# A ScalarE wait on a ring of exponentials is left out of an attention layer

## The edit

In `exp`, the wait for `o_ps` ahead of the exponentials of an even quarter is no longer issued; the wait for `s_ps` stays. Nothing else is changed: the ring, its order and every other engine's program are the same.

```diff
             def exp(self, a, b, h, k):
                 n = (b * H + h) * T + k
                 at = b * HT + h // HJ, h % HJ, k
-                if k == 0 or k == 2:
-                    last = max(self.freed[at], self.freed[at[0], at[1], k + 1])
-                    if last:
-                        a.wait_ge(self.o_ps, self.base["o_ps"] + last)
                 a.wait_ge(self.s_ps, self.base["s_ps"] + n + 1)
                 a.activation(self.ring[:, self.slot[at], :], psS[:, n % self.NB, :], ACT.Exp).then_inc(self.s_exp, 1)
```

## The program it belongs to

```python
def _L0_xcond_ref(query, key, value, tau, delta, Wq, bq, Wk, bk, Wv, bv, Wo, bo):
    q = _split_heads(query @ Wq.T + bq)
    k = _split_heads(key @ Wk.T + bk)
    v = _split_heads(value @ Wv.T + bv)
    scores = jnp.einsum('bhqd,bhkd->bhqk', q, k)
    scores = scores * tau[:, :, None, None] + delta[:, None, None, :]
    scores = scores / jnp.sqrt(jnp.asarray(DK, scores.dtype))
    p_attn = jax.nn.softmax(scores, axis=-1)
    x = jnp.einsum('bhqk,bhkd->bhqd', p_attn, v)
    x = x.transpose(0, 2, 1, 3).reshape(query.shape[0], -1, H * DK)
    return x @ Wo.T + bo

x = x + _L0_xcond_ref(_layernorm(x), ctx_1024, ctx_1024, condB_tau[:, None], fside_BxS2_0, ...)
...  # quantized FFN, windowed attention, top-two experts
x = x + _L2_xcond_ref(_layernorm(x), ctx_1024, ctx_1024, condB_tau[:, None], fside_BxS2_0, ...)
x = x + _L2_ffn_ref(_layernorm(x), L2_ffn_g_info, ...)  # grouped self-attention
...  # windowed attention, top-one experts
```

## Where the time went without the edit

| | |
|---|---|
| median of three runs | 3699.12 us |
| the profiled execution's own time | 3694.9 us |
| its span in the trace | 3693.1 us |
| TensorE matmul busy | 3005.1 us (81%) |
| VectorE busy | 2176.9 us (59%) |
| ScalarE busy | 1654.8 us (45%) |
| GpSimd busy | 741.5 us (20%) |
| exponentials, line 752 | 1536, 875.0 us |

### One profiled run, no edit

The page is one execution under the profiler, slowest core; times in us unless marked ns, Lnnn a source line. Parts: engine busy times, 40 slices in busy tenths (PEclk is TensorE's granted clock), DMA queues, the critical chain, the costliest instruction groups (busy, mean ns, idle before and its releaser), DMA issues.

```text
span 3693.1 us, 45811 instructions
## 1 busy us (share of the span) xinstructions
PE 3005.1 (81%) x14840; PEld 1578.2 (43%) x14841; DVE 2176.9 (59%) x4708; ACT 1654.8 (45%) x3038; POOL 741.5 (20%) x984
## 2 busy tenths in 40 slices
PE   5999997791876777559999983589999887798998
PEld 2334332440765545323333323434344336665555
DVE  6777775679443755467787744376666644552223
ACT  2766664467311123236666651346666551221221
POOL 3232210000010543252432101211212101003003
PEclk8999999896877579869999996789999997799999
DMA  4322221013012223343323200122222201322113
GB/s 126 90 76 76 82 70 35 1 63 108 1 49 82 92 85 97 98 102 92 90 79 99 69 24 30 55 76 74 85 59 68 62 10 53 119 88 75 39 40 107
DMA packets 179391, 260.72 MB, mean 71 GB/s; under 512 B 26666, under 2 KB 145747, under 8 KB 178547
## 3 DMA queue, kind: packets, MB, share of 16 engines
q1 hardware_dynamic: 165618, 221.37, 19.9%
q0 software_dynamic: 13568, 36.72, 3.3%
HBM read 169.81 MB, written 87.39 MB: 70 GB/s over the span
## 4 chain that ended last, share of the span: by engine, by line
PE 65%; DVE 14%; ACT 9%; issue 5%; POOL 4%; DMA 2%; SPq 1%; ACTq 0%; DVEq 0%; POOLq 0%
PE psB L620 9%; PE psS L604 8%; PE psB L574 6%; PE psS L2508 4%; PE psB L660 3%; ACT arena L752 3%; DVE arena L981 3%; PE psS L2014 2%; DVE arena L1765 2%; PE psB L2529 2%; PE psS L1259 2%; PE psS L660 2%; PE psS L1541 2%; PE psS L574 1%; ACT arena L789 1%
## 5 line engine op out<-in xcount | busy, mean ns | idle before, releaser
L752 ACT ACTIVATE arena<-psS 128x512 f32<-128x512 f32 x1536 | 875.0, 600 | 602.6 <-PE psS L604 599.2
L981 DVE TENSOR_REDUCE arena<-psB 128x1 f32<-128x512 f32 x1196 | 794.1, 685 | 320.7 <-PE psB L574 311.3
L604 PE MATMUL psS<-arena 103*128 103x512 bf16 x1536 | 592.3, 388 | 39.0 <-ACT arena L752 35.9
L574 PE MATMUL psB<-arena 101*128 101x512 bf16 x1196 | 480.4, 403 | 74.2 <-ACT arena L742 42.2
L620 PE MATMUL psB<-arena 128*32 128x512 f32 x3072 | 414.8, 613 | 4.9 <-ACT arena L752 4.9
L981 DVE TENSOR_REDUCE arena<-psS 128x1 f32<-128x512 f32 x340 | 232.9, 685 | 79.9 <-PE psS L574 77.4
L574 PEld LDWEIGHTS psB<-arena 101*128 101x128 bf16 x1196 | 117.7, 99 | 350.2 <-DVE arena L981 206.1
L604 PEld LDWEIGHTS psS<-arena 103*128 103x128 bf16 x1536 | 150.4, 99 | 234.0 <-ACT arena L752 148.8
L814 POOL TENSOR_TENSOR arena<-arena 128x256 bf16<-128x256 f32 x180 | 112.5, 657 | 583.6 <-ACT arena L789 552.1
L211 POOL TENSOR_TENSOR rstd<-lnA,nhalf 128x4 f32<-128x4 f32 x48 | 49.1, 1022 | 841.8 <-DVE lnA L168 605.0
L2508 PE MATMUL psS<-arena 128*128 x312 | 146.2, 612 | 22.2 <-ACT arena L2606 21.9
(11 more groups left out here) (525 smaller groups left out, 5220.0 us busy)
## 6 DMA issues: line engine op xcount, KB each, us to landing
scr_q<-arena SPq DMA_DIRECT2D x48, 384.0 KB, 2.9
scr_k<-arena SPq DMA_DIRECT2D x48, 384.0 KB, 4.0
arena<-scr_q SPq DMA_DIRECT2D x96, 192.0 KB, 2.9
arena<-scr_q SPq DMA_DIRECT2D x288, 64.0 KB, 2.8
arena<-scr_k SPq DMA_DIRECT2D x96, 192.0 KB, 3.2
arena<-scr_k SPq DMA_DIRECT2D x288, 64.0 KB, 2.9
scr_y<-arena SPq DMA_DIRECT2D x119, 128.0 KB, 1.7
arena<-in_ctxT SPq DMA_DIRECT2D x16, 512.0 KB, 3.9
```

The lines of the kernel that those rows point to most:

```text
L574: pe.matmul(self.MB[m % len(self.MB)], self.QS[0:MAXROW, h, t * P:(t + 1) * P], self.KS[0:MAXROW, h, :], start=True, stop=True).then_inc(s ...
L604: pe.matmul(psS[:, n % self.NB, :], self.KS[0:self.USED, h, k * P:(k + 1) * P], self.QS[0:self.USED, h, :], start=True, stop=True).then_in ...
L752: a.activation(self.ring[:, self.slot[at], :], psS[:, n % self.NB, :], ACT.Exp).then_inc(self.s_exp, 1)
L981: v.tensor_reduce(self.nm[:, t, h:h + 1], self.MB[m % len(self.MB)], AXX, ALU.max, negate=True).then_inc(self.a_max, 1)
```

## Measured

About level: a run takes 0.48% less time than it did.

The kernel with the change takes 3683.65 us (median of nine runs, 3677.27 to 3690.4) against 3700.24 us before (nine runs, 3695.24 to 3707.69). The ratio is 0.9952 with a 95% interval of 0.9939 to 0.9965: 13 to 23 us faster, where 3696 us was forecast with 3685 as the lower end.

What follows compares the result with a forecast made beforehand. TensorE was taken to set the pace, on 65% of the chain that ended last, exponentials 3%. A likeliest gain of 3 us of 3699, from fewer ScalarE wait instructions, gave 3696 us, range 3685 to 3706.

Steps and rivals of the forecast that it cites:

- A gain of 3 us: At the attention exponentials: removing one ScalarE wait per pair most likely gains 3 us of 3699, giving 3696 us.
- up to 11 us more that were doubted: Upper gain at TensorE's waits for exponentials: 180 x 0.06 more = 11 us if all issue time goes too; doubted.
- the direction and the reading of the dependency: Value matmuls are issued ahead of the pair's score tile, so the removed wait cannot end last; likeliest gain 3 us.
- The price of one separate instruction: Ahead of exponentials with two waits: 732 semaphore instructions of 17 ns, 12.4 us in all; 0.02 us each on the chain.
- the 0.06 us of issue around it: Issue time in the chain around the separate instruction, 0.06 us; its full removal was doubted.
- How often it reaches TensorE: TensorE waited for exponentials 261 + 106 times; at most half have the wait, 180 x 0.02 = 4 us.
- a wait which is met while ScalarE works is hidden: Two or three exponentials in a row take 1.08 and 1.70 us without a gap, so a wait met meanwhile costs nothing.
- exponentials which start earlier shift the side work of VectorE and ScalarE: Side work comes later at TensorE's 1.0 to 1.2 us stalls; 20 shifts of 0.6 us would give 3711 us.

## Afterwards

### Why the prediction was wrong

**The result.** A gain of 3 us was forecast, with up to 11 us more that were doubted; measured were 16.6 us (ratio 0.9952, 0.9939 to 0.9965), beyond the lower end of the range, 3685 us. The wait that was left out was indeed never the last to end: the direction and the reading of the dependency held. The price of having it did not.

**The main cause** is the place of the separate semaphore instruction. ScalarE computes the exponentials of score tiles that TensorE makes, four for each head, one for each quarter of the keys. The first and the third of them had two waits, one for a free tile of the ring that they write to and one for the score tile. With two waits written ahead of an exponential, the exponential carried the first, that for the ring, and the second, that for the score tile, became an instruction of its own between the score and the exponential. It delayed each start on an idle ScalarE by 60 ns (478 instead of 418 ns behind the start of the score matmul), and some 160 of these steps reached TensorE in the three attention layers, 160 x 0.06 = 9.6 us, less 22 steps back, mostly in the last of them: 8.3 us. A second part, 5.5 us in the trace, comes from three VectorE operations that these steps moved; it is told below. With both waits kept and only their order turned, the kernel took 3686.94 us against 3700.84, with all 732 separate instructions still there. That is 13.9 of the 16.6 us, and the rest lies within the intervals. So it is where the instruction stands that costs, and not that it is there.

The Trainium skill, "Perfetto Trace Analysis", section "Identifying Dependency Chains", says that an instruction which waits on several engines may have EventSemaphore instructions put ahead of it. The trace agrees: 732 of them stood before the exponentials. The section "DVE / Act Engine Instruction" of the same page of the Trainium skill has an instruction decoded and pushed into a wait queue before its semaphore is met; behind a separate wait this work would come after the score tile, which fits 478 against 418 ns. No run here shows the queue itself.

**Step by step.**

- The price of one separate instruction was taken as its own 17 ns, 0.02 us in the chain, and the 0.06 us of issue around it were not believed: the larger figure was in the trace and was doubted. The 17 ns are the record's length; the delay is 60 ns. It should have been read from starts: exponentials with one wait against those with two. This is the term that was mis-sized.
- How often it reaches TensorE was taken as half of TensorE's 367 waits for an exponential, 180, and only where the delayed exponential is itself the one that TensorE waits for. The number was near the 160 steps found, but by luck. Only 97 of the 367 waits were for an exponential that had the second wait. The other 270 were for the other exponential of a pair, and 266 of these had started right behind the work in front, which handed its delay on. Of the 602 starts on an idle ScalarE, 539 were of the quarters that have the wait. With the ring's wait put on the other quarters there were again 732 separate instructions, and the time was 3687.01 us against 3700.84: they cost little there, as the exponential ahead still runs.
- That a wait which is met while ScalarE works is hidden held, in the same run.
- That exponentials which start earlier shift the side work of VectorE and ScalarE was counted only as a loss, a risk of 0.6 us each. This is the term that was put at nothing on the side of the gain. The chain before held three casts of VectorE of 4.04 to 4.11 us in the second cross-attention, each caught in a run of eight GpSimd operations. 60 ns sooner they took 0.61 to 0.63 us, and TensorE got 1.07 + 0.75 us back at each, 5.5 us in all. Whoever had asked why an operation that takes 0.25 us at the median takes 4.1 three times would have seen that a small shift can pay more than itself.

**How much is due to the casts.** The trace says 5.5 us. With only the 24 waits ahead of the three casts left out, the casts were short, the layer was 5.6 us shorter and the kernel 2.1 us faster by the medians (ratio 0.9991, 0.9982 to 1.0). With all waits but these 24 left out the casts were long, and it was 8.8 us faster, where the turned order gave 13.9 and the change 16.6. That leaves 2 to 8 us by the medians. The mean granted clock differs between the runs, and 0.001 of it went with about 3 us. Compared at the same mean clock, an estimate by a straight line through times and clocks of the runs, the first kernel is 5.8 us faster than before (plus or minus 2.0) and the second 10.0 (2.1), where the turned order gives 15.0 (2.0) and the change 17. So the casts are worth about 5 us of the 17, give or take 2 to 3. With the wait left out in the second cross-attention alone, which has the casts, the kernel took 3694.79 us, in the other two layers alone 3692.31, both against 3700.84; at the same mean clock these are gains of 8.4 and 7.6 us (1.6 and 1.8), so about half of the gain is the one layer's with the casts. The share of the last of the three layers cannot be read from its length in a trace, as the next paragraph tells.

**Why a pair of traces misled** (8.4 us between the profiled executions, 16.6 between the medians): in the last attention layer the granted clock was at its lower level, 1.2 GHz, for 43.8 us in the changed kernel's profiled execution and 31.1 us in that of before, and the same matmuls took TensorE 550.3 instead of 545.1 us. With that layer's code as before it still took 604.9 and 607.1 us in two runs, against 602.3. In all four kernels whose code there lost the delay it took 605.7 to 605.8 us, with the clock low for 43.8 to 43.9 us. Whether the clock is lower there by chance or because of the change stays open.

### What to carry to other kernels

Look which wait an instruction with two waits carries itself: here it was the one written first, and the one written last became an instruction on the path. Write first the wait that ends last, or leave out the one that another covers. Price a wait by the start of what it guards behind what releases it, with and without, and not by the length of its record. Before small shifts are priced, look at the chain for operations far above their own median: they are where 60 ns can turn into microseconds. Where the granted clock differs from run to run, compare times at the same mean clock beside the medians.

### What was not expected of the hardware

- A met wait can cost 60 ns: 478 ns from score matmul to exponential with the separate instruction between, 416 to 418 ns without it or with the two waits turned.
- A VectorE cast of 128x16 elements (fp32 to bf16, in SBUF, 0.25 us at the median of before) had two outcomes when it met a run of GpSimd operations of about 0.59 us each. It was let in behind the one that ran (0.61 to 0.65 us) or had to wait for the end of the whole run (4.01 to 4.11 us). In the second cross-attention it came within the second operation of a run of eight. By the records of all eight traces it was let in when it came 22 to 126 ns behind that operation's start, held for the whole run at 113 to 212 ns, and let in again when it came over 0.4 us behind it. The first two overlap, and these starts are rough, so no threshold is shown. The subtraction behind the cast had one case of the kind, 4.14 us before, and it stayed at 4.15 us with the change: a shift does not free every one. The Trainium skill, "SBUF — State Buffer", section "SBUF: two separate sides", says that VectorE and GpSimd share a pair of ports under an exclusive lock, which the one that starts first holds for the whole instruction. That they block one another agrees with the trace. But one lock of that kind ends with one GpSimd instruction, of about 0.6 us here, and the cast waited through seven in a row; the measurement decides.
